# Token mix of a recurrent stage done once per chunk of four steps, with the mixing layer's products and gate later in the slot

## Chip, cores and metric

The kernel runs on one core of one Trainium2 chip. The metric is the device time of one execution in microseconds (us); of the kernel before there are three timed runs, and their median counts. The engines are TensorE (PE: matmuls; PEld: its weight loads), VectorE (DVE), ScalarE (ACT), GpSimd (POOL) and SyncE (SP, which issues the DMAs). Each engine runs its own program in order and waits on semaphores for the others.

## The reference

The input x has 64 sequences of 64 tokens with 256 channels. Four layers are applied one behind the other, each as x = x + ffn(cond(x)). The change lies in the second one and touches the third:

```python
x = x + _L0_ffn_ref(_L0_cond_ref(x, ...), ...)
x = x + _L1_ffn_ref(_L1_cond_ref(x, cond_1024, Wx, Wh, b), W_r, W_k, W_v, mu_r, mu_k)
x = x + _L2_ffn_ref(_L2_cond_ref(x, cond_1024, Wx, Wh, b), ...)
x = x + _L3_ffn_ref(_L3_cond_ref(cond_1024, x, ...), ...)

# _L1_cond_ref and _L2_cond_ref: an LSTM over the tokens
a = xw_t + prev_h @ Wh
next_c = sigmoid(a_f) * prev_c + sigmoid(a_i) * tanh(a_g)
next_h = sigmoid(a_o) * tanh(next_c)

# _L1_ffn_ref: the mixing layer, on the LSTM's output x
xr = mu_r * x + (1.0 - mu_r) * x_prev      # x_prev: the token before
xk = mu_k * x + (1.0 - mu_k) * x_prev
r = sigmoid(xr @ W_r.T)
k = square(relu(xk @ W_k.T))
out = r * (k @ W_v.T)
```

## The kernel before

Channels lie on the 128 partitions, in two blocks, and tokens of all 64 sequences on the free axis, so one time step of a layer is a tile of 128 x 128 (two blocks of 64 sequences). The first layer (`l0_*`) runs alone, then a wave of slots (`wave_pe`, `wave_act`, `wave_dve` and the wave's part on GpSimd), then the attention of the third layer (`l2_*`) and the last layer (`l3_*`).

In the wave 64 time steps are cut into 16 chunks of CT = 4 steps. Slot q works on five stages at once, each on another chunk (`stages`): X1, the input products of the first LSTM, on chunk q; S1, the four steps of the first LSTM, on chunk q-1; F, the mixing layer, and X2, the input products of the second LSTM, both on chunk q-2; S2, the four steps of the second LSTM, on chunk q-3. There are 19 slots: four written out, eleven in a loop, four written out again. All five stages are there in slots 3 to 15, all but X1 in slot 16; slot 17 has F, X2 and S2, and slot 2 has X1, S1, F and X2.

Within a slot every engine goes through the steps s = 0 to 3. On TensorE each step is: the recurrent products of layer 1 (`gates(0, ...)`, 48 small fp16 matmuls, L452), the units of `UNITS[2s]`, the recurrent products of layer 2 (`gates(1, ...)`), the units of `UNITS[2s+1]`. A unit is a group of matmuls into one PSUM bank; a triple such as ("X1", 1, 3) names the stage, its part, and the bank. X1 units are fp16 (L494), F and X2 units fp32 (L502). A unit waits until its bank's last user has been read (`wait_bank`). The first X2 unit of a chunk also waits for `x2_done`, which GpSimd signals when it has added the mixing layer's output to x (`residual`, L1678). The unit v of F waits for the square of k (`square`, L1649).

VectorE runs for each step `lstm(0, ...)`, the half step of layer 1, and then `lstm(1, ...)`, that of layer 2. A half step is: gate sums from PSUM (L620, twice), three instructions on the cell (L625, L628, L631), the new state (L636), and its two fp16 parts (L639 shi, L641 slo), which TensorE needs for the layer's next step. ScalarE does the gates' tanh (L563) and the cell's tanh (L568) in between, and reads the units' banks (L537, L546, L552). In step 2, between the two layers, VectorE also runs `gate_v` (L650): it multiplies the mixing layer's v with its gate, and GpSimd's `residual` waits for it.

GpSimd's order in a slot is: in step 0 `square`, in step 2 `residual` and then `halves` (L1687 to L1691: the next chunk of x split in two fp16 parts for X1), and in every step, behind these, `mix(c, s)`: five instructions on a 128 x 128 tile (L1663 to L1672), that make one step's columns of xk and xr. The units k and r of F wait for the four steps of a chunk.

Of the kernel before, what the change touches and what calls it, by code (L numbers as in the profile page):

```python
# [10 lines left out]
ALU = mybir.AluOpType  # L11
# [33 lines left out]
def build(nc, a, out):  # L45
    with ExitStack() as ctx:
# [337 lines left out]
        UNITS = [[("X1", 0, 0)], [("F", "k", 1)], [("F", "r", 2), ("X1", 1, 3)], [("F", "v", 0)],  # L384
                 [("X1", 2, 1)], [("X1", 3, 2)], [("X2", 0, 3), ("X2", 1, 0)], [("X2", 2, 1), ("X2", 3, 2)]]
# [53 lines left out]
        def wave_pe(pe):  # L439
# [24 lines left out]
            def unit(q, u):  # L464
# [5 lines left out]
                if stage_ in ("X1", "X2"):  # L470
                    l = int(stage_[1]) - 1
                    w, blocks, signal = wx[l], (2 * j, 2 * j + 1), f"{stage_}_done"
                    if j == 0 and l:
                        pe.wait_ge(sg("wx_ready"), 10)
                        pe.wait_ge(sg("x2_done"), c + 1)
                    elif j == 0:
                        pe.wait_ge(sg("wx_split"), 2)
                        pe.wait_ge(sg("x1_split"), c + 1)
                else:
                    w = {"k": wk, "r": wr, "v": wv}[j]  # L480
                    rhs = {"k": xk, "r": xr, "v": ksq}[j]
                    blocks, signal = (0, 1), f"{j}_done"
                    pe.wait_ge(sg({"k": "xk_mixed", "r": "xr_mixed", "v": "k_squared"}[j]),
                               (1 if j == "v" else CT) * (c + 1))
                    if first(c):
                        pe.wait_ge(sg("mub"), 2 * KB + 1)
# [100 lines left out]
        def wave_dve(dve):  # L587
# [65 lines left out]
            def slot(q):  # L653
                st = stages(q)
                for s in range(CT):
                    if st["S1"] is not None:
                        lstm(0, st["S1"], s)
                    if st["F"] is not None and s == 2:
                        gate_v(st["F"])
# [90 lines left out]
        def turn_copy(act, g):  # L750

            if g == 0:
                act.wait_ge(sg("xr_mixed"), T)
# [883 lines left out]
        def _(pool):  # L1637
# [13 lines left out]
            def mix(c, s):  # L1651


                t = CT * c + s
                flat = lambda x, u: x[:, :, bass.ds(u, 1), :].rearrange("p k a n -> p k (a n)")
                now, prev = flat(h1, t + 1), flat(h1, t)
                if s == 0 and not first(c):

                    pool.wait_ge(sg("k_done"), c)
                    pool.wait_ge(sg("r_done"), c)  # L1660
                pool.wait_ge(sg("state0"), t + 1)
                pool.nop(nofuse=True)
                pool.tensor_tensor(dms, now, prev, ALU.subtract).then_inc(sg("mix_own"), 1)  # L1663
                pool.wait_ge(sg("mix_own"), 3 * t + 1)
                pool.tensor_tensor(mk, dms, mub[:, 0], ALU.mult).then_inc(sg("mix_own"), 1)
                pool.tensor_tensor(mr, dms, mub[:, 1], ALU.mult).then_inc(sg("mix_own"), 1)
                pool.wait_ge(sg("mix_own"), 3 * t + 2)
                pool.nop(nofuse=True)
                pool.tensor_tensor(xk[:, :, s * N:(s + 1) * N], mk, prev, ALU.add).then_inc(sg("xk_mixed"), 1)
                pool.wait_ge(sg("mix_own"), 3 * t + 3)  # L1670
                pool.nop(nofuse=True)
                pool.tensor_tensor(xr[:, :, s * N:(s + 1) * N], mr, prev, ALU.add).then_inc(sg("xr_mixed"), 1)  # L1672
# [7 lines left out]
            def halves(c):  # L1680
# [119 lines left out]
```

## Time and profile before

| | us |
|---|---|
| timed runs, median (lowest, highest) of 3 | 1066.73 (1065.58, 1068.73) |
| the profiled execution, its own time | 1069.13 |
| its span in the trace | 1067.3 |
| PE busy | 907.3 (85%) |
| DVE busy | 774.4 (73%) |
| ACT busy | 522.9 (49%) |
| POOL busy | 366.8 (34%) |

The span is what the trace covers; 1.8 us of the execution lie around it. The busy shares are means over stages of different kinds. The wave lasts from about 129 to 676 us of the span. Rows of a timeline give start, duration (both in us), engine, line, operation and tiles, how many instructions were merged, and in brackets the idle time before them with the one that ended it. Times in it are counted from the span's start.

### The profile page before, as it was taken

The numbers are of one execution on the slowest core, as the hardware profiler recorded it, in microseconds if no ns is written. First come the engines' busy times: TensorE is split into PE (matmuls) and PEld (weight loads), VectorE is DVE, ScalarE is ACT, GpSimd is POOL, SyncE is SP. The second block draws the span as 40 slices with busy tenths as digits, with TensorE's granted clock in tenths as the row PEclk, the third lists the DMA queues.
The fourth block names the chain that finished last, engine by engine and source line by source line (L and its number), as shares of the span: only waits on it lengthen the run. The fifth ranks groups of instructions, "written<-read, shape, count | busy, mean of one in ns | idle before, by whom it ended". The sixth has DMA issues, their size and how long they took to land.

```text
span 1067.3 us, 29647 instructions
## 1 busy us (share of the span) xinstructions
PE 907.3 (85%) x10944; PEld 714.4 (67%) x10974; DVE 774.4 (73%) x2017; ACT 522.9 (49%) x1152; POOL 366.8 (34%) x647
## 2 busy tenths in 40 slices
PE   3999769998998989989899979869586788888886
PEld 2444358887877778877788866559254566666664
DVE  0565655887777777778778875587658588899885
ACT  0122244545545454544554544710498567777674
POOL 0000145543435434355344340006810034444443
PEclk8999989999999999999999999979698699999999
DMA  9110000000000000000000003100030001111111
GB/s 362 68 40 1 0 2 2 22 2 1 0 0 0 0 0 0 0 0 0 0 0 1 3 1 120 56 15 1 1 119 1 11 11 40 39 39 39 39 50 50
DMA packets 11977, 30.33 MB, mean 28 GB/s; under 512 B 1169, under 2 KB 9618, under 8 KB 10130
## 3 DMA queue, kind: packets, MB, share of 16 engines
q1 hardware_dynamic: 11922, 29.57, 7.5%
q8 instruction: 37, 0.61, 0.2%
q14 instruction: 18, 0.15, 0.0%
HBM read 21.18 MB, written 4.19 MB: 24 GB/s over the span
## 4 chain that ended last, share of the span: by engine, by line
PE 33%; DVE 29%; ACT 19%; issue 11%; DMA 3%; POOL 2%; DVEq 2%; ACTq 1%; SPq 0%; POOLq 0%
ACT area_s L563 6%; PE bank L502 5%; PE wide L1319 5%; DVE h L636 4%; DVE area_s L620 4%; PE wide L452 4%; ACT area_x L537 3%; ACT tc L568 3%; DVE shi L639 3%; DVE area_s L628 3%; DVE cel L631 3%; PE bank L208 3%; PE wide L805 2%; DMA area_x<-in_lowu 2%; POOL h L1084 2%
## 5 line engine op out<-in xcount | busy, mean ns | idle before, releaser
L563 ACT ACTIVATE area_s<-area_s 128x256 f32<-128x256 f32 x256 | 103.7, 417 | 215.7 <-DVE area_s L620 213.9
L452 PE MATMUL wide<-shi,area_h 128*128 128x64 f16 x4032 | 160.5, 194 | 20.4 <-DVE shi L639 18.8
L452 PEld LDWEIGHTS wide<-shi,area_h 128*128 128x128 f16 x4032 | 139.8, 98 | 43.6 <-DVE shi L639 37.0
L620 DVE SCALAR_TENSOR_TENSOR area_s<-wide,mx,area_x 128x256 f32<-128x256 f32 x252 | 111.0, 476 | 31.6 <-PE wide L452 20.6
L502 PE MATMUL bank<-res,area_w 128*128 (+1 forms) x512 | 118.3, 384 | 15.2 <-ACT area_x L537 11.8
L502 PEld LDWEIGHTS bank<-res,area_w 128*128 128x128 f32 x512 | 94.8, 190 | 28.9 <-issue 17.2
L636 DVE SCALAR_TENSOR_TENSOR h<-area_s,tc 128x128 f32 (+1 forms) x128 | 52.7, 412 | 69.6 <-ACT tc L568 69.6
L502 PE MATMUL bank<-area_s 128*128 128x256 f32 x384 | 94.1, 388 | 9.8 <-POOL area_s L1649 9.8
L494 PE MATMUL bank<-area_w 128*128 (+1 forms) x768 | 94.9, 275 | 8.8 <-ACT area_x L537 5.8
L452 PE MATMUL wide<-slo,area_h 128*128 128x64 f16 x2016 | 101.0, 194 | 0.0
L494 PEld LDWEIGHTS bank<-area_w 128*128 128x128 f16 x768 | 72.7, 99 | 21.2 <-issue 10.6
L502 PEld LDWEIGHTS bank<-area_s 128*128 128x128 f32 x384 | 69.2, 190 | 18.6 <-issue 10.9
L452 PEld LDWEIGHTS wide<-slo,area_h 128*128 128x128 f16 x2016 | 76.6, 98 | 0.9
L1649 POOL TENSOR_TENSOR area_s<-area_s 128x512 f32<-128x512 f32 x16 | 16.6, 1041 | 169.4 <-ACT area_s L546 169.4
L537 ACT ACTIVATE area_x<-bank,vec,invx 128x256 f32 (+1 forms) x128 | 64.6, 555 | 5.8 <-PE bank L494 5.8
L568 ACT ACTIVATE tc<-cel 128x128 f32<-128x128 f32 x128 | 39.7, 310 | 56.6 <-DVE cel L631 56.6
L628 DVE SCALAR_TENSOR_TENSOR area_s<-area_s,cel 128x128 f32<-128x128 f32 x128 | 55.7, 435 | 9.1 <-ACT area_s L563 3.1
L1567 POOL TENSOR_TENSOR area_x<-area_x,cond 128x128 f32<-128x128 f32 x64 | 29.3, 458 | 95.7 <-DVE area_x L1484 95.7
L625 DVE SCALAR_TENSOR_TENSOR area_s<-area_s 128x128 f32<-128x128 f32 x128 | 51.4, 401 | 10.4
L1319 PE MATMUL wide<-area_w,area_x 128*128 128x512 bf16 x226 | 55.3, 385 | 2.7 <-ACT area_x L1436 1.2
L631 DVE SCALAR_TENSOR_TENSOR cel<-area_s 128x128 f32<-128x128 f32 x128 | 51.0, 399 | 4.4
L641 DVE SCALAR_TENSOR_TENSOR slo<-h,shi 128x128 f16<-128x128 f16 (+1 forms) x128 | 49.8, 389 | 4.4
(223 smaller groups left out, 1869.6 us busy)
## 6 DMA issues: line engine op xcount, KB each, us to landing
res<-in_xt SPq DMA_DIRECT2D x2, 2048.0 KB, 14.0
area_x<-res SPq DMA_DIRECT2D x16, 256.0 KB, 2.5
out_xt<-h SPq DMA_DIRECT2D x16, 256.0 KB, 2.2
area_w<-in_wqkv SPq DMA_DIRECT2D x1, 3072.0 KB, 10.8
area_w<-in_wh SPq DMA_DIRECT2D x2, 1024.0 KB, 12.3
area_w<-in_wx SPq DMA_DIRECT2D x2, 1024.0 KB, 23.4
area_s<-in_wsm SPq DMA_DIRECT2D x1, 1024.0 KB, 5.4
area_x<-in_lowv SPq DMA_DIRECT2D x1, 1024.0 KB, 7.4
```

Of the source, the lines that this page charges most:

```text
L452: mm = pe.matmul(gps[l][half][:, b * N:(b + 1) * N], w[l][:, k, col], s_[l][:, k, :], start=(start and w is ws[0] and b == 0 and k == 0), ...
L494: mm = pe.matmul(bank[b][:, h * CC:(h + 1) * CC], w[:, k, m * P:(m + 1) * P], half(lo, k), start=(n == 0), stop=(n == 3 * KB - 1))
L502: mm = pe.matmul(bank[b][:, h * CC:(h + 1) * CC], w[:, k, m * P:(m + 1) * P], r_, start=(k == 0), stop=(k == KB - 1))
L537: act.activation(xw[l][:, bass.ds(par, 1), :, 2 * j + h, :], bank[b][:, h * CC:(h + 1) * CC].rearrange("p (a s n) -> p a s n", a=1, s=CT), ...
L563: act.activation(gat[l][:, v, :], pre[l][:, v, :], ACT.Tanh).then_inc(sg(f"tanh{ab}{l}"), 1)
L568: act.activation(tc[l][:], cel[l][:], ACT.Tanh, scale=0.5).then_inc(sg(f"tanhC{l}"), 1)
L620: dve.scalar_tensor_tensor(pre[l][:, v, :], gps[l][half][:, 0:PB // 2 * N].rearrange("p (b n) -> p b n", n=N), inv, xv[:, v, :], ALU.mult, ...
L625: dve.scalar_tensor_tensor(mi[l], g[:, 0:2, :], 1.0, g[:, 2:4, :], ALU.add, ALU.mult)\
L628: dve.scalar_tensor_tensor(mf[l], g[:, 4:6, :], 1.0, cel[l][:], ALU.add, ALU.mult)\
L631: dve.scalar_tensor_tensor(cel[l][:], mf[l], 0.5, mi[l], ALU.mult, ALU.add)\
L636: dve.scalar_tensor_tensor(ht, g[:, 6:8, :].rearrange("p k (a n) -> p k a n", a=1), 1.0, as4(tc[l]), ALU.add, ALU.mult).then_inc(sg(f"stat ...
L1319: mm = pe.matmul(dest[:, half * 512:half * 512 + 512], xqt[:, k, :], w[:, k, half * 512:half * 512 + 512], start=(k == 0), stop=(k == KB - 1))
```

## The change

GpSimd's mix is done once per chunk, on four steps at once: `mix(c)` behind everything else of the slot, five instructions on 128 x 512, in place in xk and xr. Its signals `xk_mixed` and `xr_mixed` count chunks instead of steps. The split of the next chunk (`halves`) moves to step 0, with a wait for the split before it; the square to step 2; the residual to step 3. On TensorE the units k and r go from steps 0 and 1 to step 1, v from step 1 to step 2, X1's second unit from step 1 to step 0, with other banks; the X2 units stay in step 3. On VectorE the gate goes from step 2 to step 3.

```diff
-        UNITS = [[("X1", 0, 0)], [("F", "k", 1)], [("F", "r", 2), ("X1", 1, 3)], [("F", "v", 0)],
-                 [("X1", 2, 1)], [("X1", 3, 2)], [("X2", 0, 3), ("X2", 1, 0)], [("X2", 2, 1), ("X2", 3, 2)]]
+        UNITS = [[("X1", 0, 0)], [("X1", 1, 3)], [("F", "k", 1)], [("F", "r", 2)],
+                 [("X1", 2, 3), ("F", "v", 0)], [("X1", 3, 1)], [("X2", 0, 2), ("X2", 1, 3)],
+                 [("X2", 2, 0), ("X2", 3, 1)]]
...
-                               (1 if j == "v" else CT) * (c + 1))
+                               c + 1)
...
-                    if st["F"] is not None and s == 2:
+                    if st["F"] is not None and s == 3:
                         gate_v(st["F"])
...
-                act.wait_ge(sg("xr_mixed"), T)
+                act.wait_ge(sg("xr_mixed"), NC)
...
+            def mix(c):
+                steps = lambda t: h1[:, :, bass.ds(t, CT), :].rearrange("p k t n -> p k (t n)")
+                now, prev = steps(CT * c + 1), steps(CT * c)
+                mu = lambda j: mub[:, j].unsqueeze(2).to_broadcast([P, KB, CT, N])
+                by_step = lambda x: x.rearrange("p k (s n) -> p k s n", n=N)
+                if not first(c):
                     pool.wait_ge(sg("k_done"), c)
                     pool.wait_ge(sg("r_done"), c)
+                pool.wait_ge(sg("state0"), CT * (c + 1))
                 pool.nop(nofuse=True)
+                pool.tensor_tensor(xr, now, prev, ALU.subtract).then_inc(sg("mix_own"), 1)
+                pool.wait_ge(sg("mix_own"), 3 * c + 1)
+                pool.tensor_tensor(by_step(xk), by_step(xr), mu(0), ALU.mult).then_inc(sg("mix_own"), 1)
+                pool.wait_ge(sg("mix_own"), 3 * c + 2)
                 pool.nop(nofuse=True)
+                pool.tensor_tensor(xk, xk, prev, ALU.add).then_inc(sg("xk_mixed"), 1)
+                pool.tensor_tensor(by_step(xr), by_step(xr), mu(1), ALU.mult).then_inc(sg("mix_own"), 1)
+                pool.wait_ge(sg("mix_own"), 3 * c + 3)
                 pool.nop(nofuse=True)
+                pool.tensor_tensor(xr, xr, prev, ALU.add).then_inc(sg("xr_mixed"), 1)
...
+                pool.wait_ge(sg("x1_split"), c)
+                pool.nop(nofuse=True)
                 pool.tensor_tensor(xscaled, x, scale, ALU.mult).then_inc(sg("x1_high"), 1)
...
                 for s in range(CT):
-                    if s == 0 and st["F"] is not None:
+                    if s == 2 and st["F"] is not None:
                         square(st["F"])
-                    if s == 2 and st["F"] is not None:
+                    if s == 3 and st["F"] is not None:
                         residual(st["F"])
-                    if s == 2 and st["X1"] is not None:
+                    if s == 0 and st["X1"] is not None:
                         if not isinstance(q, int) or q + 1 < NC:
                             halves(st["X1"] + 1)
-                    if st["S1"] is not None:
-                        mix(st["S1"], s)
+                if st["S1"] is not None:
+                    mix(st["S1"])
```

Lines below the units stand one further down in the changed kernel (L620 is L621 there, L650 is L651). In the rows of the order that follow, `area_s` holds the gates and the mixing layer's tiles, `area_w` and `area_h` the weights, `bank` and `wide` are PSUM, and the waits are in brackets.

VectorE in the loop, before: around the gate, the end of layer 1's half step of step 2 and the start of layer 2's.

```order
L639 TENSOR_SCALAR shi<-h 128x128 [waits state0]
L641 SCALAR_TENSOR_TENSOR slo<-h,shi 128x128 [waits s_hi0]
L650 SCALAR_TENSOR_TENSOR area_s<-area_s,bank 128x512 [waits x2_done,r_tanh,v_done]
L620 ISA [waits gatesA1]
L620 SCALAR_TENSOR_TENSOR area_s<-wide,mx,area_x 128x256
```

VectorE in the loop, changed: from the gate to the end of the loop.

```order
L651 SCALAR_TENSOR_TENSOR area_s<-area_s,bank 128x512 [waits x2_done,r_tanh,v_done]
L621 ISA [waits gatesA1]
L621 SCALAR_TENSOR_TENSOR area_s<-wide,mx,area_x 128x256
...
L626 SCALAR_TENSOR_TENSOR area_s<-area_s 128x128 [waits tanhA1]
L629 SCALAR_TENSOR_TENSOR area_s<-area_s,cel 128x128 [waits tanhB1]
...
L632 SCALAR_TENSOR_TENSOR cel<-area_s 128x128 [waits own1]
...
L640 TENSOR_SCALAR shi<-h 128x128 [waits state1]
L642 SCALAR_TENSOR_TENSOR slo<-h,shi 128x128 [waits s_hi1]
L414 REGISTER_ALU
L414 COMPARE_AND_BRANCH
```

The gate now stands ahead of the last half step of the slot, layer 2's of step 3; before, two more half steps followed that one.

TensorE in the loop, changed: step 3, from layer 1's recurrent products to layer 2's. Apart from the banks this is as before.

```order
L453 MATMUL wide<-shi,area_h 128x64 [waits s_hi0]
...
L503 ISA [waits x2_done,wx_ready,r_tanh]
L503 MATMUL bank<-res,area_w 128x256
...
L503 MATMUL bank<-res,area_w 128x256 [waits X1_read]
L503 MATMUL bank<-res,area_w 128x256 x3
L453 MATMUL wide<-shi,area_h 128x64 [waits s_hi1]
```

X2's first two units, with their wait for `x2_done`, stand ahead of layer 2's products, which wait for nothing but the layer's own state.

GpSimd in the loop, changed: the whole slot, without its register and wait rows.

```order
L1689 TENSOR_TENSOR area_w<-res,mx 128x512
...
L1690 TENSOR_TENSOR area_w<-res,mx 128x512
...
L1693 TENSOR_TENSOR area_w<-area_w 128x512
...
L1650 TENSOR_TENSOR area_s<-area_s 128x512 [waits v_done]
...
L1678 TENSOR_TENSOR res<-area_s,res 128x2x256
...
L1663 TENSOR_TENSOR area_s<-h 128x512
...
L1665 TENSOR_TENSOR area_s<-area_s,area_w 128x512 [waits mix_own]
...
L1668 TENSOR_TENSOR area_s<-area_s,h 128x512 [waits mix_own]
L1669 TENSOR_TENSOR area_s<-area_s,area_w 128x512
...
L1672 TENSOR_TENSOR area_s<-area_s,h 128x512 [waits mix_own]
```

Before, the slot began with the square and had five small mix instructions behind it, behind step 1, behind the split in step 2 and in step 3; now split, square, residual and the mix follow each other, and the mix of one slot is followed at once by the split of the next.

## Rows read from the trace of the kernel before

**Rows 1.** Timeline of VectorE in one steady slot: start, duration, what, [idle before].

```profile
411.54 0.88 DVE L620 SCALAR_TENSOR_TENSOR area_s<-wide,mx,area_x 128x256 f32<-128x256 f32 x2 [0.53 <-issue]
...
418.36 0.87 DVE L620 SCALAR_TENSOR_TENSOR area_s<-wide,mx,area_x 128x256 f32<-128x256 f32 x2
...
422.44 0.86 DVE L620 SCALAR_TENSOR_TENSOR area_s<-wide,mx,area_x 128x256 f32<-128x256 f32 x2
...
426.61 0.87 DVE L620 SCALAR_TENSOR_TENSOR area_s<-wide,mx,area_x 128x256 f32<-128x256 f32 x2
...
429.86 0.68 DVE L650 SCALAR_TENSOR_TENSOR area_s<-area_s,bank 128x512 f32<-128x512 f32 x1
430.45 0.87 DVE L620 SCALAR_TENSOR_TENSOR area_s<-wide,mx,area_x 128x256 f32<-128x256 f32 x2
...
432.11 1.12 DVE L628 SCALAR_TENSOR_TENSOR area_s<-area_s,cel 128x128 f32<-128x128 f32 x1
...
436.60 0.86 DVE L620 SCALAR_TENSOR_TENSOR area_s<-wide,mx,area_x 128x256 f32<-128x256 f32 x2
...
440.21 0.86 DVE L620 SCALAR_TENSOR_TENSOR area_s<-wide,mx,area_x 128x256 f32<-128x256 f32 x2
...
444.76 0.88 DVE L620 SCALAR_TENSOR_TENSOR area_s<-wide,mx,area_x 128x256 f32<-128x256 f32 x2 [0.53 <-issue]
```

**Rows 2.** Timeline of GpSimd in the same slot: square, residual, last instruction of the split.

```profile
420.33 1.04 POOL L1649 TENSOR_TENSOR area_s<-area_s 128x512 f32<-128x512 f32 x1 [11.57 <-ACT area_s L546]
...
430.77 1.27 POOL L1678 TENSOR_TENSOR res<-area_s,res 128x512 f32 x1 [4.82 <-DVE area_s L650]
...
434.38 1.16 POOL L1691 TENSOR_TENSOR area_w<-area_w 128x512 f32 x1 [0.24 <-POOL area_w L1688]
```

**Rows 3.** Line L620 in the whole run: duration in ns, min/median/max, first and last.

```profile
L620 DVE SCALAR_TENSOR_TENSOR area_s<-wide,mx,area_x x252: 467/476/486, 140.0 to 672.8; 128x256 f32<-128x256 f32 x126
```

**Rows 4.** Groups by line: one of the mix's five (busy us, mean ns, idle before).

```profile
L1666 POOL TENSOR_TENSOR cb<-area_w 128x128 f32<-128x128 f32 x64 | 31.3, 489 | 0.0
```

**Rows 5.** Timeline of TensorE, step 3 of the same slot, to the next slot's start.

```profile
432.31 3.72 PE L502 MATMUL bank<-res,area_w 128*128 x16 [1.07 <-ACT area_x L537]
436.13 0.64 PE L452 MATMUL wide<-shi,area_h 128*128 128x64 f16 x16
...
437.68 3.70 PE L502 MATMUL bank<-res,area_w 128*128 x16
441.21 0.63 PE L452 MATMUL wide<-shi,area_h 128*128 128x64 f16 x16
```

**Rows 6.** Timeline of VectorE in slot 1, a half step that waits for TensorE.

```profile
151.35 0.48 DVE L620 SCALAR_TENSOR_TENSOR area_s<-wide,mx,area_x 128x256 f32<-128x256 f32 x1 [0.50 <-PE wide L452]
```

**Rows 7.** Timeline of TensorE in slots 1 and 2, starts behind longer idle times.

```profile
138.53 1.03 PE L452 MATMUL wide<-shi,area_h 128*128 128x64 f16 x16 [2.69 <-DVE shi L639]
...
150.42 0.64 PE L452 MATMUL wide<-shi,area_h 128*128 128x64 f16 x16 [2.32 <-DVE shi L639]
...
154.73 0.64 PE L452 MATMUL wide<-shi,area_h 128*128 128x64 f16 x16 [2.73 <-DVE shi L639]
```

**Rows 8.** One steady slot: length, busy time by engine, then granted clock, DMA.

```profile
408.00:441.03 33.03, 29.94 (x489) 26.34 (x488) 25.83 (x65) 15.88 (x42) 14.22 (x25) 1.00 0.00 0
```

**Rows 9.** The same view of slices of slots 1 and 2.

```profile
138.00:140.00 2.00, 1.47 (x28) 1.47 (x29) 0.90 (x3) 0.80 (x2) 1.56 (x4) 0.58 0.00 0
140.00:142.00 2.00, 2.00 (x30) 1.79 (x28) 1.17 (x3) 0.58 (x2) 0.59 (x2) 0.56 0.03 8
...
156.00:158.00 2.00, 2.00 (x25) 1.69 (x23) 1.00 (x3) 0.83 (x2) 0.80 (x2) 0.50 0.00 0
```

**Rows 10.** Timeline of VectorE, from step 3 of slot 16 to step 3 of slot 17.

```profile
627.80 0.87 DVE L620 SCALAR_TENSOR_TENSOR area_s<-wide,mx,area_x 128x256 f32<-128x256 f32 x2
...
635.71 1.10 DVE L620 SCALAR_TENSOR_TENSOR area_s<-wide,mx,area_x 128x256 f32<-128x256 f32 x2 [0.72 <-PE wide L452]
...
651.63 0.48 DVE L620 SCALAR_TENSOR_TENSOR area_s<-wide,mx,area_x 128x256 f32<-128x256 f32 x1 [3.34 <-PE wide L452]
```

More of the change, by code:

```diff
@@ L1649, in square @@
                 pool.tensor_tensor(ksq[:], kact[:], kact[:], ALU.mult).then_inc(sg("k_squared"), 1)
[L1651 to L1657, printed above, removed]
+            def mix(c):
[4 more added lines that the diff above has]
+                if not first(c):
@@ L1659, in mix @@
                     pool.wait_ge(sg("k_done"), c)
                     pool.wait_ge(sg("r_done"), c)
-                pool.wait_ge(sg("state0"), t + 1)
+                pool.wait_ge(sg("state0"), CT * (c + 1))
                 pool.nop(nofuse=True)
[L1663 to L1666, printed above, removed]
@@ L1667, in mix @@
-                pool.wait_ge(sg("mix_own"), 3 * t + 2)
+                pool.tensor_tensor(xr, now, prev, ALU.subtract).then_inc(sg("mix_own"), 1)
+                pool.wait_ge(sg("mix_own"), 3 * c + 1)
+                pool.tensor_tensor(by_step(xk), by_step(xr), mu(0), ALU.mult).then_inc(sg("mix_own"), 1)
+                pool.wait_ge(sg("mix_own"), 3 * c + 2)
                 pool.nop(nofuse=True)
-                pool.tensor_tensor(xk[:, :, s * N:(s + 1) * N], mk, prev, ALU.add).then_inc(sg("xk_mixed"), 1)
@@ L1670, in mix @@
-                pool.wait_ge(sg("mix_own"), 3 * t + 3)
+                pool.tensor_tensor(xk, xk, prev, ALU.add).then_inc(sg("xk_mixed"), 1)
+                pool.tensor_tensor(by_step(xr), by_step(xr), mu(1), ALU.mult).then_inc(sg("mix_own"), 1)
+                pool.wait_ge(sg("mix_own"), 3 * c + 3)
                 pool.nop(nofuse=True)
-                pool.tensor_tensor(xr[:, :, s * N:(s + 1) * N], mr, prev, ALU.add).then_inc(sg("xr_mixed"), 1)
+                pool.tensor_tensor(xr, xr, prev, ALU.add).then_inc(sg("xr_mixed"), 1)
```

## Prediction

> **What bounds the kernel now.** I read the page first: a span of 1067.3 us, in the table above. TensorE has the largest share, but that says little about the wave of slots, which holds the change, so I went to the timeline of one engine at a time over one steady slot. On VectorE the line to follow is L620, the first instruction of each layer's step. Its starts [rows 1] give the rhythm: 411.54 and 418.36 (layer 1 and layer 2 of step 0 lie between them, 6.82 us, so 3.41 us for each), then 422.44, 426.61, 430.45, 436.60, 440.21 and 444.76. A whole slot is 444.76 - 411.54 = 33.22 us. Eight undisturbed half steps would be 8 x 3.41 = 27.3 us, so 5.9 us of a slot is delay. Where is it? VectorE waits for TensorE almost nowhere in that list (only the 0.53 us of loop overhead has a bracket). It is the two-input instructions of VectorE that become long: L628 takes 1.12 us at 432.11, while GpSimd runs its residual and split [rows 1, 2], and the half step around it takes 436.60 - 430.45 = 6.15 us. L620 itself, with one input in PSUM, never does: 467 to 486 ns over 252 executions [rows 3]. So the slot is a serial chain of VectorE, ScalarE and a short run of TensorE, stretched where GpSimd works, and TensorE keeps just ahead of it.
>
> **What the change takes away.** GpSimd's mix falls from 20 instructions of about 0.49 us a slot (64 of each line in the run, [rows 4]) to 5 of the size of the residual, the square and the split, 1.04 to 1.27 us [rows 2]: 9.8 us become 5 x 1.1 = 5.5 us. More important is where they lie: mix, residual and split leave steps 1 and 2, where the half steps took 4.08, 4.17, 3.84 and 6.15 us [rows 1], 18.24 in all. There only the square is left. I take 3.41 for three of them and 4.0 for the one that meets the square (its own row in the present order gives 4.08, with a bit of mix in it): 14.2 us, so **4.0 us less** a slot. Step 0 stays at 6.82.
>
> **What the change adds.** The gate of the mixing layer on VectorE (L650) moves from step 2 to step 3, behind layer 1's half step and ahead of layer 2's. The first product of the X2 input, which waits for the residual of the same chunk, keeps its place: on TensorE it stands in step 3, ahead of layer 2's gates. Now these two facts bite. Call the start of layer 1's L620 in step 3 time 0.
> - The gate can start at 429.86 - 426.61 = 3.25 [rows 1]. GpSimd's residual ends 430.77 + 1.27 - 429.86 = 2.18 later, at 5.43, and X2's product starts 432.31 - 429.86 = 2.45 after the gate, at 5.70 [rows 1, 2, 5].
> - Its 16 matmuls take 441.21 - 437.68 = 3.53 [rows 5]: 9.23. Only now come layer 2's gates, and L620 follows 151.35 - 150.42 = 0.93 behind their start [rows 6, 7]: 10.16, say 10.2.
> - Before, the same stretch was 440.21 - 436.60 = 3.61, because the residual had been released one whole half step earlier and X2 ran beside it. **6.6 us more** a slot. Everything queued behind X2's product on TensorE (layer 2's gates, X2's second half, the next slot's gates) goes with it, and VectorE stands still.
>
> From layer 2's L620 in step 3 to layer 1's in the next slot it was 444.76 - 440.21 = 4.55. Now the mix, at 5.43 behind the residual, costs nothing while VectorE stands still, but with a gap or two like the 0.24 in [rows 2] it ends at 11.2, and the next slot's split (3 x 1.1 + 0.24) at about 15.0. The two-input instructions of this half step begin about 0.95 after L620 starts (its own 0.87 and a short way through ScalarE), at 11.15. In the disturbed half step of the trace GpSimd lay on them from about 431.4 to 436.0, 4.6 us, and cost 6.15 - 3.41 = 2.74; here it lies on them for 3.85, so 2.3. That gives 3.41 + 2.3 + 0.53 = 6.25, and layer 1 starts its next slot at 16.45. From below this is bounded by TensorE: layer 2's gates (437.68 - 436.13 = 1.55), X2's second 3.53 and 0.93 put it at 15.25 at least.
>
> So without anything else a slot takes 16.45 + 6.82 + 14.2 = 37.5 us, 4.3 more; with the lower bound, 3.1 more.
>
> **TensorE's clock.** From the end of layer 1's gates in step 3 to X2 at 5.70 TensorE now idles for some 6 us in each slot (those gates end near time 0). In the present steady slot X2's own wait is the longest, 1.07 us [rows 5], and the granted clock is 1.00 [rows 8]. In the first slots there are three longer waits to compare [rows 7, 9]: after 2.69 us idle the next 16 matmuls took 1.03 us where they take 0.64, and the granted clock was 0.58 and 0.56 in the two slices from 138 to 142, that is 1.2 GHz for most of them; after 2.32 us it stayed at 2.4 GHz; after 2.73 it fell a little later, to 0.50 from 156 to 158. An idle of 6 us is beyond all of these, so I count on the drop. Its price: no row shows the X2 matmuls at 1.2 GHz, so it lies between 0 and their doubling, 3.5 us. I take the time lost in the two slices, 2.00 x 0.42 + 2.00 x 0.44 = 1.7 us, since the resumed work there had the same kind of start. Then layer 2's L620 is at 11.9, the split lies on less of its half step (2.15 us, 1.3 instead of 2.3), TensorE's floor becomes 16.95, and layer 1 restarts at 3.41 + 1.3 + 0.53 later, at 17.15: a slot of 38.2, **5.0 more**. The price of the clock is thus only 0.7 net. With 3.5 us TensorE is the bound, layer 1 restarts at 18.8, and a slot costs 6.7 more.
>
> The Trainium skill, page "TensorE: Matmul & The Clock Gate", section "HAM oscillation — how this bites in real kernels", says that a kernel whose bursts of matmuls are parted by waits can start every burst at the low clock, which speaks against this change. The rows above show it after two waits out of three. By the rule alone the sum below stands as it is; without it, it would be the 68 us of the first rival.
>
> **The sum.** Layer 2, the mixing layer and layer 1 overlap in 14 slots; the gate runs in 16, one for each chunk. Thirteen whole periods: 13 x 5.0 = 65. The step 3 of the last of the 14: from 627.80 to 635.71 [rows 10] it took 7.91. Outside the loop X2 starts at 5.5, ends with the clock at 10.7, layer 2's gates at 12.25, X2's second half at 15.8, next L620 16.8: +8.9. The slot after it has no layer 1; from 635.71 to 651.63 it took 15.92. There the square is waited for (L620 of its third step at 10.25), the gate starts at 13.7 behind it, X2 at 15.95 + 3.53 + 1.7, L620 at 22.1: +6.2. The first slots lose a residual's wait and gain a quieter start: 0 to 4, taken as 2. In all 65 + 8.9 + 6.2 + 2 = 82 us. On the profiled run, 1069.1 us (span 1067.3 and 1.8 around it), that is 1151; on the median of 1066.7, **1149 us**.
>
> Edits with no price: the product of the mixed k waits for the mix of a whole chunk, but that is ready near 9 and TensorE reaches it near 22; TensorE's wait for the square is covered by the X1 product ahead of it; the new banks wait for readings that end a step earlier; the split's new wait is for its own earlier result. If the stall of step 3 were gone, the mix would lie on layer 2's and layer 1's half steps and cost up to 4.
>
> **Rivals.**
> 1. The stall as above, but the clock holds: 13 x 4.3 + 7.2 + 4.5 + 0 = 68, 1135 us. For it: one wait of 2.32 us left the clock alone, and the two that hurt came at the start. Against it: 6 us is far longer. Chance 0.27.
> 2. The clock costs the full doubling: 13 x 6.7 + 10.8 + 8.1 + 4 = 110, 1177 us. Chance 0.13, as the slices above cost half of that.
> 3. The other side: X2 does not wait for this residual in time, and the relief of GpSimd decides. GpSimd's busy time is 14.2 us a slot now [rows 8], and 5.4 of delay (5.9 less the loop's 0.53) goes with it; with 4.3 less it would save 5.4 x 4.3 / 14.2 = 1.6 a slot, 14 x 1.6 = 23 us: 1044 us. It decides as soon as the wait of layer 2's gates in step 3 is under 1.6 us, that is, if X2 starts before 0.7. The code's order speaks against it: the gate stands behind layer 1's half step, which alone is 3.25. Chance 0.04.
> 4. The two balance, with less stretching at the turn of the slot than its lower bound: within 0.3%. Chance 0.03.
>
> **How the numbers follow.** The forecast with the clock has 0.53. A measurement of this kernel can tell some 0.3% from no change, 3 us. Faster 0.04, same 0.03, slower 0.93. The range runs from the lower bound of the turn without the clock, 13 x 3.1 + 7 + 4 = 51 (1118), to rival 2 (1177); I widen the lower end to 1115, since the price of the turn is the softest term.
>
> **What would show it.** In the profile after: L620 of layer 2 in step 3 idle for some 6 to 8 us with TensorE's gates as its releaser, 14 times; X2's first product waiting about 6 us for the residual; half steps of 3.4 us in steps 1 and 2; L1672 gone from step 1; the granted clock under 1.00 in slices around X2. A slot of 37 to 39 us. It is wrong if X2's first product starts within 2 us of layer 1's gates, or if VectorE's half steps of steps 1 and 2 stay at 4 us.

## The result, and the profile after

| | before | after |
|---|---|---|
| median of 4 runs, us | 1066.15 (1065.45 to 1068.73) | 1155.73 (1153.8 to 1161.13) |
| ratio, 95% interval | | 1.0844 [1.0801, 1.0886] |
| profiled execution, its own time (span), us | 1069.13 (1067.3) | 1154.65 (1152.9) |
| mean granted clock | 0.960 | 0.917 |

The changed kernel is 89.6 us slower by the medians, 85.6 by the two spans. The forecast was 1149 in a range of 1115 to 1177. Of the page: GpSimd and VectorE have less to do than before, TensorE seems to have more, and one group of matmuls now has idle time ahead of it that it didn't have.

```profile
PE 922.3 (80%) x10944; PEld 733.4 (64%) x10974; DVE 723.1 (63%) x2017; ACT 523.8 (45%) x1152; POOL 324.8 (28%) x407
L503 PE MATMUL bank<-res,area_w 128*128 (+1 forms) x512 | 145.3, 447 | 103.4 <-POOL res L1678 103.4
```

VectorE fell from 774.4 to 723.1 us for the same 2017 instructions: fewer of them are lengthened beside GpSimd. The 512 matmuls of X2 (L503, L502 before) take 145 us, and TensorE stood idle for 103.4 us ahead of them, all of it put down to GpSimd's residual.

One steady slot on VectorE, the same line as in [rows 1], from step 3 (440.04) to step 3 of the next slot (477.59):

```profile
440.04 0.87 DVE L621 SCALAR_TENSOR_TENSOR area_s<-wide,mx,area_x 128x256 f32<-128x256 f32 x2
...
443.41 0.68 DVE L651 SCALAR_TENSOR_TENSOR area_s<-area_s,bank 128x512 f32<-128x512 f32 x1
451.86 0.48 DVE L621 SCALAR_TENSOR_TENSOR area_s<-wide,mx,area_x 128x256 f32<-128x256 f32 x1 [7.77 <-PE wide L453]
...
457.02 0.96 DVE L621 SCALAR_TENSOR_TENSOR area_s<-wide,mx,area_x 128x256 f32<-128x256 f32 x2 [0.53 <-PE wide L453]
...
463.93 0.87 DVE L621 SCALAR_TENSOR_TENSOR area_s<-wide,mx,area_x 128x256 f32<-128x256 f32 x2
...
477.59 0.87 DVE L621 SCALAR_TENSOR_TENSOR area_s<-wide,mx,area_x 128x256 f32<-128x256 f32 x2
```

The half steps of steps 1 and 2 now take 477.59 - 463.93 = 13.66 us, where they took 18.24. Against that stands the bracket at 451.86: VectorE idles for 7.77 us (7.76 to 8.54 in all 14 slots of this kind), and TensorE's gates of layer 2 end it. A slot takes 37.55 us, where it took 33.0 on the mean of eleven (33.22 in [rows 1]). What TensorE waits for there is in its own timeline, and in GpSimd's:

```profile
445.86 5.15 PE L503 MATMUL bank<-res,area_w 128*128 x16 [6.87 <-POOL res L1678]
450.84 0.63 PE L453 MATMUL wide<-shi,area_h 128*128 128x64 f16 x16
```

```profile
444.32 1.26 POOL L1678 TENSOR_TENSOR res<-area_s,res 128x512 f32 x1 [11.55 <-DVE area_s L651]
...
450.94 1.27 POOL L1672 TENSOR_TENSOR area_s<-area_s,h 128x512 f32<-128x512 f32 x1
452.17 1.04 POOL L1689 TENSOR_TENSOR area_w<-res,mx 128x512 f32<-128x512 f32 x1
```

The chain reads: gate 443.41, residual 444.32, X2's first half 445.86, layer 2's gates 450.84, VectorE again 451.86. The mix, from 445.54 on, lies in VectorE's idle time nearly to its end at 452.21; the split behind it lies on the next half step, which takes 457.02 - 451.86 = 5.16 us. X2's first 16 matmuls last 450.84 - 445.86 = 4.98 us until the gates follow, where 3.53 were read before, for the second 16 [rows 5]. The windows view says why; its last numbers are granted clock, DMA share and GB/s, and its first pair TensorE's busy time and count:

```profile
442.00:444.00 2.00, 0.00 (x0) 0.00 (x0) 1.33 (x5) 0.47 (x2) 0.00 (x0) 0.50 0.00 0
...
446.00:448.00 2.00, 2.00 (x5) 1.64 (x6) 0.00 (x0) 0.00 (x0) 1.92 (x2) 0.50 0.00 0
448.00:450.00 2.00, 2.00 (x9) 1.67 (x9) 0.00 (x0) 0.00 (x0) 1.85 (x3) 0.80 0.00 0
```

The clock falls to 0.50 (1.2 GHz) while TensorE is idle and comes back to 2.4 GHz only while X2's first half runs, in the last of these slices. The same for the whole span, by the starts of layer 1's L620 or L621 in step 3, and by the last one of the wave:

| stretch | before, us | after, us | difference | forecast |
|---|---|---|---|---|
| span's start to slot 3 | 205.73 | 214.19 | +8.5 | +2 |
| eleven periods to slot 14 | 363.00 | 413.61 | +50.6 (4.6 each) | +55 |
| two periods, to slots 15 and 16 | 59.07 | 73.27 | +14.2 (7.1 each) | +10 |
| slot 16 to slot 17 | 7.91 | 17.53 | +9.6 | +8.9 |
| slot 17 | 15.92 | 21.84 | +5.9 | +6.2 |
| from there to the wave's last | 21.20 | 21.20 | 0 | 0 |
| behind the wave | 394.47 | 391.26 | -3.2 | 0 |
| sum | 1067.3 | 1152.9 | +85.6 | +82 |

The points of before that [rows 3, 10] don't hold, and those of after (the wave's last starts at 761.64):

```profile
205.73 0.86 DVE L620 SCALAR_TENSOR_TENSOR area_s<-wide,mx,area_x 128x256 f32<-128x256 f32 x2
...
568.73 0.86 DVE L620 SCALAR_TENSOR_TENSOR area_s<-wide,mx,area_x 128x256 f32<-128x256 f32 x2
```

```profile
214.19 0.87 DVE L621 SCALAR_TENSOR_TENSOR area_s<-wide,mx,area_x 128x256 f32<-128x256 f32 x2
...
627.80 0.87 DVE L621 SCALAR_TENSOR_TENSOR area_s<-wide,mx,area_x 128x256 f32<-128x256 f32 x2
...
701.07 0.87 DVE L621 SCALAR_TENSOR_TENSOR area_s<-wide,mx,area_x 128x256 f32<-128x256 f32 x2
...
718.60 0.95 DVE L621 SCALAR_TENSOR_TENSOR area_s<-wide,mx,area_x 128x256 f32<-128x256 f32 x2 [0.96 <-ACT area_x L538]
...
740.44 0.48 DVE L621 SCALAR_TENSOR_TENSOR area_s<-wide,mx,area_x 128x256 f32<-128x256 f32 x1 [7.67 <-PE wide L453]
```

### The profile page after: what moved, and what is told of

It reads as the page before. It is cut to its first block, busy times and chain, and to the rows that moved or that the text cites. A ratio compares the mean times of both kernels' runs of the same rounds, so it can differ in the third digit from the quotient of the medians.

```text
span 1152.9 us, 29135 instructions
## 1 busy us (share of the span) xinstructions
PE 922.3 (80%) x10944; PEld 733.4 (64%) x10974; DVE 723.1 (63%) x2017; ACT 523.8 (45%) x1152; POOL 324.8 (28%) x407
## 4 chain that ended last, share of the span: by engine, by line
PE 37%; DVE 25%; ACT 18%; issue 10%; POOL 4%; DMA 2%; DVEq 2%; ACTq 1%; SPq 0%; POOLq 0%
PE bank L503 10%; DVE area_s L621 5%; ACT area_s L564 5%; ACT area_x L538 5%; PE wide L1320 4%; PE wide L453 4%; DVE h L637 4%; ACT tc L569 3%; PE bank L208 3%; DVE shi L640 2%; PE wide L806 2%; POOL res L1678 2%; POOL h L1085 2%; DMA area_x<-in_lowu 2%; DVE cel L632 1%
## 5 line engine op out<-in xcount | busy, mean ns | idle before, releaser
L503 PE MATMUL bank<-res,area_w 128*128 (+1 forms) x512 | 145.3, 447 | 103.4 <-POOL res L1678 103.4
L621 DVE SCALAR_TENSOR_TENSOR area_s<-wide,mx,area_x 128x256 f32<-128x256 f32 x252 | 113.8, 480 | 164.0 <-PE wide L453 157.3
L503 PEld LDWEIGHTS bank<-res,area_w 128*128 128x128 f32 x512 | 114.3, 229 | 124.7 <-issue 105.5
L453 PEld LDWEIGHTS wide<-shi,area_h 128*128 128x128 f16 x4032 | 143.8, 98 | 27.2 <-DVE shi L640 15.7
L503 PE MATMUL bank<-area_s 128*128 128x256 f32 x384 | 94.2, 388 | 2.8 <-POOL area_s L1650 2.8
L637 DVE SCALAR_TENSOR_TENSOR h<-area_s,tc 128x128 f32 (+1 forms) x128 | 47.2, 369 | 68.2 <-ACT tc L569 68.2
L503 PEld LDWEIGHTS bank<-area_s 128*128 128x128 f32 x384 | 69.3, 190 | 13.6 <-issue 6.1
L1678 POOL TENSOR_TENSOR res<-area_s,res 128x512 f32 (+1 forms) x16 | 20.2, 1262 | 178.4 <-DVE area_s L651 178.4
L538 ACT ACTIVATE area_x<-bank,vec 128x256 f32 (+1 forms) x128 | 52.1, 476 | 13.8 <-PE bank L503 13.8
L629 DVE SCALAR_TENSOR_TENSOR area_s<-area_s,cel 128x128 f32<-128x128 f32 x128 | 44.4, 347 | 18.5 <-ACT area_s L564 10.1
L1577 POOL TENSOR_SCALAR area_x<-area_x 128x512 f32<-128x512 f32 x64 | 44.4, 696 | 3.0
## 6 DMA issues: line engine op xcount, KB each, us to landing
res<-in_xt SPq DMA_DIRECT2D x2, 2048.0 KB, 13.9
```

The costliest lines, as they stand in the source:

```text
L453: mm = pe.matmul(gps[l][half][:, b * N:(b + 1) * N], w[l][:, k, col], s_[l][:, k, :], start=(start and w is ws[0] and b == 0 and k == 0), ...
L503: mm = pe.matmul(bank[b][:, h * CC:(h + 1) * CC], w[:, k, m * P:(m + 1) * P], r_, start=(k == 0), stop=(k == KB - 1))
L538: act.activation(xw[l][:, bass.ds(par, 1), :, 2 * j + h, :], bank[b][:, h * CC:(h + 1) * CC].rearrange("p (a s n) -> p a s n", a=1, s=CT), ...
L621: dve.scalar_tensor_tensor(pre[l][:, v, :], gps[l][half][:, 0:PB // 2 * N].rearrange("p (b n) -> p b n", n=N), inv, xv[:, v, :], ALU.mult, ...
L629: dve.scalar_tensor_tensor(mf[l], g[:, 4:6, :], 1.0, cel[l][:], ALU.add, ALU.mult)\
L637: dve.scalar_tensor_tensor(ht, g[:, 6:8, :].rearrange("p k (a n) -> p k a n", a=1), 1.0, as4(tc[l]), ALU.add, ALU.mult).then_inc(sg(f"stat ...
```

## The experiments

The theory is that the loss is a queue: X2 stands ahead of layer 2's gates on TensorE and waits for a residual that comes one step later than before, that is two half steps of VectorE; the low clock is a second cost of the same wait. The rivals are the merged mix, which lies in one lump on VectorE's work, and the order of the units. Each run was timed in three rounds beside the kernel before.

**1. The gate and the residual back in step 2, all else as changed.** The first of the two edited lines, on VectorE (the one ahead of `residual` on GpSimd is edited alike):

```diff
-                    if st["F"] is not None and s == 3:
+                    if st["F"] is not None and s == 2:
                         gate_v(st["F"])
```

> The changed kernel with two things put back: VectorE's gate and GpSimd's residual stand in step 2 again; the merged mix, the split in step 0 and the new order of TensorE's units stay. If the stall of step 3 is the cause: X2's first product no longer waits some 7 us, layer 2's L621 in step 3 follows layer 1's by about 3.6 us, and a slot costs 6.9 + 2.3 (split on layer 1's step 0) + 15.0 (steps 1 and 2 with gate and residual) + 3.6 + 6.7 (mix on layer 2's step 3) = 34.5 us, 1.5 more than the kernel before: about 1087 us, between 1066 and 1100. If the merged mix or the new unit order is what makes it slow: above 1120 us.

Measured: 1079.88 us (1076.12 to 1080.95), ratio 1.0121 [1.0095, 1.0147]. So 76 of the 89.6 us are the late gate and residual. X2 and VectorE no longer wait for either, and a slot takes 33.25 us (from gate to gate, 404.42 to 437.67; 34.5 was expected). But it isn't shorter than before, since mix and split now lie on the turn of the slot, from layer 2's L621 of step 3 to layer 1's in the next slot. VectorE, from layer 2 in step 3 to layer 2 in step 0 of the next slot:

```profile
411.94 0.87 DVE L621 SCALAR_TENSOR_TENSOR area_s<-wide,mx,area_x 128x256 f32<-128x256 f32 x2
...
419.69 0.86 DVE L621 SCALAR_TENSOR_TENSOR area_s<-wide,mx,area_x 128x256 f32<-128x256 f32 x2
...
423.99 0.88 DVE L621 SCALAR_TENSOR_TENSOR area_s<-wide,mx,area_x 128x256 f32<-128x256 f32 x2
```

The turn takes 419.69 - 411.94 = 7.75 us instead of 4.55 [rows 1], and the half step behind it 4.30 instead of 3.4: +4.1 together, which takes back what steps 1 and 2 gained. The 14 us that remain over the kernel before are mostly outside the loop.

**2. The late gate and residual alone, in the kernel before.** The same two lines, edited the other way.

> The kernel before with only the gate and the residual moved to step 3; mix per step, split, square and units as before. If the stall is the cause, it is here in full: 6.6 us and 1.5 for the clock in step 3, about 0.7 more at the turn of the slot, less some 2 us that gate and residual no longer cost in step 2: 6.5 a slot and about 15 at both ends, 1171 us, between 1150 and 1185. If the merged mix is the cause, it stays at 1066.

Measured: 1191.18 us (1189.64 to 1193.11), ratio 1.1178 [1.1155, 1.12], above the range expected. The stall is there without any other part of the change. TensorE, then VectorE:

```profile
420.17 5.38 PE L502 MATMUL bank<-res,area_w 128*128 x16 [8.20 <-POOL res L1678]
```

```profile
426.40 0.48 DVE L620 SCALAR_TENSOR_TENSOR area_s<-wide,mx,area_x 128x256 f32<-128x256 f32 x1 [8.11 <-PE wide L452]
```

A slot takes 40.9 us here, 7.9 more than before; in the changed kernel the same stall costs 37.55 - 33.25 = 4.3 more than in run 1. The stretch with the stall itself grew by as much in both (layer 2's L620 of step 3 at 12.16 instead of 3.61 us behind layer 1's here, 11.82 instead of 3.37 there). The difference is cover: in the changed kernel the mix lies in VectorE's idle time and the turn takes 5.16 us, where run 1 has mix and split on it and takes 7.75; here the square, the split and two of the mixes stay on steps 1 and 2. I had set the price of the stall alone too low because I took it as one number, without what it hides.

**3. The merged mix alone, in the kernel before.** `mix(c)` with its signals, and the split's new wait; units, square, gate and residual as before.

```diff
-                    if st["S1"] is not None:
-                        mix(st["S1"], s)
+                if st["S1"] is not None:
+                    mix(st["S1"])
```

> The kernel before with the mix done once per chunk behind the slot's steps (and the split's wait for the split before it); gate, residual, split, square and units stay where they were. If GpSimd's long instructions hold VectorE about as much per microsecond as the short ones (0.3 to 0.5): steps 1 lose 0.8 us, the turn of the slot gains 2 to 3 with 6.4 us of mix on it, net 0 to +1.5 a slot: 1064 to 1088 us. If only GpSimd's busy time counts (6.4 instead of 9.8 us a slot): about 1.3 less a slot, 1048 us. Above 1100 the merge itself would be a cause of the slowdown.

Measured: 1093.86 us (1092.71 to 1097.42), ratio 1.0265 [1.0233, 1.0298]: a loss of 28, above the range expected (up to 22) and below the 1100 us from which I would have called the merge a cause. So it is a smaller cost of its own. A slot takes 34.9 us. Here is VectorE in the turn of the slot, with GpSimd beside it:

```profile
415.38 0.87 DVE L620 SCALAR_TENSOR_TENSOR area_s<-wide,mx,area_x 128x256 f32<-128x256 f32 x2
...
416.73 1.37 DVE L628 SCALAR_TENSOR_TENSOR area_s<-area_s,cel 128x128 f32<-128x128 f32 x1
418.13 1.39 DVE L631 SCALAR_TENSOR_TENSOR cel<-area_s 128x128 f32<-128x128 f32 x1
...
420.83 1.31 DVE L639 TENSOR_SCALAR shi<-h 128x128 f16 x1
...
422.99 0.88 DVE L620 SCALAR_TENSOR_TENSOR area_s<-wide,mx,area_x 128x256 f32<-128x256 f32 x2 [0.53 <-issue]
```

```profile
416.67 1.28 POOL L1664 TENSOR_TENSOR area_s<-area_s,area_w 128x512 f32<-128x512 f32 x1
418.11 1.26 POOL L1667 TENSOR_TENSOR area_s<-area_s,h 128x512 f32<-128x512 f32 x1 [0.16 <-POOL area_s L1664]
...
420.79 1.26 POOL L1671 TENSOR_TENSOR area_s<-area_s,h 128x512 f32<-128x512 f32 x1
```

L628, L631 and L639 take 0.29, 0.29 and 0.23 us undisturbed. Each now lasts 1.3 to 1.4, and ends some 0.1 us behind the end of one of GpSimd's instructions of 1.3 us. Beside the small mix of the kernel before, L628 and L631 took 0.48 and 0.50, the length of one of its instructions [rows 4]:

```profile
423.79 0.48 DVE L628 SCALAR_TENSOR_TENSOR area_s<-area_s,cel 128x128 f32<-128x128 f32 x1
424.31 0.50 DVE L631 SCALAR_TENSOR_TENSOR cel<-area_s 128x128 f32<-128x128 f32 x1
```

So in these rows an instruction of VectorE that begins beside one of GpSimd's lasts until that one ends: where both begin together about one whole GpSimd instruction, whatever its own size. Five long instructions in one half step then cost more (turn 7.61 instead of 4.55, +3.06) than twenty short ones over a slot gave back (steps 1 and 2: 17.1 instead of 18.2), although GpSimd's work is less. The Trainium skill, page "SBUF — State Buffer", section "Who interferes with whom", says that a VectorE instruction with two SBUF inputs contends with a GpSimd instruction that reads SBUF, that the pair of ports they share is an exclusive lock, that issue order decides who blocks, and that an instruction with at most one SBUF input outside the two-port modes is not touched. The rows agree for two of them: 1.37 against 1.28 us for L628, while L620, with one input in PSUM, keeps 0.87 for its two at 415.38. L639 has one input and is held all the same; in which mode it runs, no row shows.

**4. The changed kernel with the mix of single steps.** The diff of run 3 turned round, with the old body of `mix`, on the changed kernel.

> The changed kernel with the mix done per step again; everything else as changed. If the merge helps under the stall, because it lies in the time in which VectorE stands still: three of the four small mixes come back on steps 0 to 2 at about 0.5 us each and the split at the turn comes earlier: 0.5 to 1.5 more a slot, 1160 to 1178 us. If the merge is what costs: below 1140.

Measured: 1232.26 us (1231.04 to 1234.5), ratio 1.1561 [1.153, 1.1593], far above the range: I had missed a dependence. The small mix of step 0 overwrites xr, so it waits until the unit r of the chunk before is done, and r now runs in step 1. GpSimd works in order, so the square behind the mix comes late (423.81), and v behind that. GpSimd, then TensorE:

```profile
419.15 0.46 POOL L1664 TENSOR_TENSOR area_w<-h 128x128 f32 x1 [17.14 <-PE bank L503]
```

```profile
425.04 3.75 PE L503 MATMUL bank<-area_s 128*128 128x256 f32 x8 [3.59 <-POOL area_s L1650]
...
440.04 5.81 PE L503 MATMUL bank<-res,area_w 128*128 x16 [6.24 <-POOL res L1679]
```

There are two stalls in a slot instead of one. The run says nothing on the price of the merge by itself; it says that the new order of units needs the merged mix. By the other three the change splits into +28 (merge alone), -14 (units, split and square, 1093.86 to 1079.88) and +76 (gate and residual). These parts hold for this order only: with gate and residual first it is +125 (run 2), and -35 for all the rest together.

**5. Is it the clock? Filler for TensorE.** 48 matmuls into the bank that X2 is about to use, ahead of its wait; X2 overwrites them.

```diff
                         pe.wait_ge(sg("wx_ready"), 10)
+                        for _ in range(48):
+                            pe.matmul(bank[b][:, 0:CC], whi[0][:, 0, 0:P], whi[0][:, 1, 0:CC],
+                                      start=True, stop=True)
                         pe.wait_ge(sg("x2_done"), c + 1)
```

> The changed kernel with 48 matmuls more (256 columns, fp16, into X2's bank, which X2 then overwrites) ahead of X2's wait for the residual, about 5.2 us of work in TensorE's 6.9 us gap. If the idle time is why the clock falls: granted clock near 1.00 in the whole slot, X2's first 16 matmuls in 3.5 us instead of 5.0, and 0.5 to 1.45 us less in 16 slots: 1133 to 1148 us. If the clock does not hang on that gap: 1156 us and X2's 5.0 us stay.

Measured: 1145.6 us (1142.7 to 1148.25), ratio 1.0756 [1.0734, 1.0777]; mean clock 0.967. The clock keeps 1.00 in the slot, and X2 takes 3.55 us until layer 2's gates. TensorE, then VectorE, which had its gate at 398.96:

```profile
401.30 3.72 PE L506 MATMUL bank<-res,area_w 128*128 x16 [1.51 <-POOL res L1681]
```

```profile
405.87 0.48 DVE L624 SCALAR_TENSOR_TENSOR area_s<-wide,mx,area_x 128x256 f32<-128x256 f32 x1 [6.23 <-PE wide L453]
...
412.51 0.88 DVE L624 SCALAR_TENSOR_TENSOR area_s<-wide,mx,area_x 128x256 f32<-128x256 f32 x2 [0.53 <-issue]
```

The stall is 6.23 instead of 7.77 us, but the half step behind it takes 412.51 - 405.87 = 6.64 instead of 5.16: VectorE is back earlier and meets more of the mix and the split. A slot of the loop takes 37.40 instead of 37.55. So most of the 10 us won lie outside the loop, and in it the low clock costs 0.15 us a slot, though it lengthens X2 by 1.4.

**6. X2 behind layer 2's gates.** All four units of X2 in the last place of the slot, in the changed kernel.

```diff
-                 [("X1", 2, 3), ("F", "v", 0)], [("X1", 3, 1)], [("X2", 0, 2), ("X2", 1, 3)],
-                 [("X2", 2, 0), ("X2", 3, 1)]]
+                 [("X1", 2, 3), ("F", "v", 0)], [("X1", 3, 1)], [],
+                 [("X2", 0, 2), ("X2", 1, 3), ("X2", 2, 0), ("X2", 3, 1)]]
```

> The changed kernel with X2's first two units put behind layer 2's products of step 3 instead of ahead of them; the gate stays in step 3. If the stall works through TensorE's order: layer 2's L621 starts about 4.1 us behind layer 1's and not 11.8, and the next slot's first L621 is bounded by the whole X2 ahead of it: 5.8 + 7.1 + 0.95 = 13.9 us without and 15.3 with a fall of the clock, where the changed kernel has 17.0. A slot falls by 3.1 or 1.7 us, some 15 times: 1110 to 1130 us. If GpSimd's long instructions are the cause, it stays at 1156.

Measured: 1147.89 us (1147.77 to 1149.81), ratio 1.0774 [1.0755, 1.0794]. The wait of layer 2 is gone (L621 at 403.10, 3.96 behind layer 1), yet the slot takes 37.5 as before: the next slot's gates now stand behind 32 matmuls that take 10 us. TensorE, VectorE, and one window, with the granted clock third last:

```profile
404.96 10.06 PE L503 MATMUL bank<-res,area_w 128*128 x32 [4.43 <-POOL res L1678]
```

```profile
415.94 1.11 DVE L621 SCALAR_TENSOR_TENSOR area_s<-wide,mx,area_x 128x256 f32<-128x256 f32 x2 [5.54 <-PE wide L453]
```

```profile
408.00:410.00 2.00, 2.00 (x6) 1.56 (x6) 1.97 (x2) 0.84 (x2) 1.99 (x2) 0.50 0.00 0
```

From layer 1's L621 in step 3 to the next slot's it is 16.8 us, where I had expected 13.9, or 15.3 with the clock falling, and the gain is 8 us instead of 26 to 46. Whether the clock ate it, run 7 tells.

**7. Run 6 with filler**, 36 matmuls in the place of run 5's 48.

> X2's units behind layer 2's products of step 3, as in the run before that did so, and 36 filler matmuls ahead of X2's wait, about 3.9 us of work in the 4.4 us gap. If the low clock is what gave that run's gain back (there X2's 32 matmuls took 9.9 us): they take 7.1 us, the next slot's first L621 stands about 13.9 us behind layer 1's of step 3 and not 16.8, GpSimd's split takes about 1 us of it back, and a slot falls by 1.5 to 2.5 us: 1112 to 1130 us. If something else holds that L621: about 1146 us.

Measured: 1116.58 us (1115.27 to 1116.76), ratio 1.0463 [1.0444, 1.0482]; mean clock 0.961. TensorE, then VectorE:

```profile
426.99 7.17 PE L506 MATMUL bank<-res,area_w 128*128 x32 [0.39 <-POOL res L1681]
```

```profile
425.25 0.87 DVE L624 SCALAR_TENSOR_TENSOR area_s<-wide,mx,area_x 128x256 f32<-128x256 f32 x2
...
435.08 1.11 DVE L624 SCALAR_TENSOR_TENSOR area_s<-wide,mx,area_x 128x256 f32<-128x256 f32 x2 [2.54 <-PE wide L453]
```

Half a microsecond of idle time instead of 4.4, 7.2 us instead of 10, a slot of 34.95 instead of 37.55. So the same low clock that was worth 0.15 us a slot in run 5 is worth 2.6 here, where nothing else fills VectorE's wait. The rest of a slot's loss, 34.95 against 33.0, stands in this place: 2.54 us of idle time, and ahead of it the half step that mix and split lengthen. X2's 32 matmuls have nowhere to run but between the residual and the next slot; that this is why the rest stays is read from the order, no run tried it.

**8. A version that beats both.** If GpSimd's long instructions lengthen VectorE's short ones, the split's two multiplications are worth moving to ScalarE, which is busy for 49% of the span and adds no such instruction. In the kernel before, with nothing of the change; `scaled_x` is called behind layer 1's cell tanh of step 2, and GpSimd keeps the subtraction:

```diff
+                act.activation(xscaled, x, ACT.Identity, scale=mx[:, 18:19]).then_inc(sg("x1_high"), 1)
+                act.activation(xs[:, bass.ds(c % 2, 1), 0].rearrange("p a k x -> p (a k) x"), x,
+                               ACT.Identity, scale=mx[:, 18:19]).then_inc(sg("x1_high"), 1)
...
-                pool.tensor_tensor(xscaled, x, scale, ALU.mult).then_inc(sg("x1_high"), 1)
-                pool.tensor_tensor(buf(0), x, scale, ALU.mult).then_inc(sg("x1_high"), 1)
```

> The kernel before, but the two multiplications of the split (two of GpSimd's three instructions of it) run on ScalarE, behind the cell's tanh of layer 1 in step 2; GpSimd keeps the subtraction. If what stretches VectorE's steps is GpSimd's time on them: 2.2 us less of it in the half step that takes 6.15 us, at 0.6 a microsecond 1.3 less a slot, 1048 us, between 1044 and 1058. If ScalarE's 1.2 us more lie on the chain, it gives that back: 1066 or more.

Measured: 1052.43 us (1050.02 to 1052.74), ratio 0.9863 [0.9837, 0.989], within the range expected and 13 us below the kernel before beside it. The disturbed half step, 6.15 us in [rows 1], takes 427.49 - 422.37 = 5.12, and a slot 435.63 - 403.64 = 31.99:

```profile
403.64 0.88 DVE L638 SCALAR_TENSOR_TENSOR area_s<-wide,mx,area_x 128x256 f32<-128x256 f32 x2 [0.53 <-issue]
...
422.37 0.87 DVE L638 SCALAR_TENSOR_TENSOR area_s<-wide,mx,area_x 128x256 f32<-128x256 f32 x2
427.49 0.86 DVE L638 SCALAR_TENSOR_TENSOR area_s<-wide,mx,area_x 128x256 f32<-128x256 f32 x2
...
435.63 0.88 DVE L638 SCALAR_TENSOR_TENSOR area_s<-wide,mx,area_x 128x256 f32<-128x256 f32 x2 [0.53 <-issue]
```

The same edit on top of run 1 was not tried.

## Why the prediction was right, and where its sizes were off

The direction and the mechanism held: a residual released later, X2 waiting for it in front of layer 2's gates, the clock falling in the gap. Measured from layer 1's L621 in step 3, forecast in brackets: gate 3.37 (3.25), X2 5.82 (5.70), layer 2's gates 10.80 (10.93), layer 2's L621 11.82 (11.9), layer 1's next slot 16.98 (17.15). Step 0 then took 6.91 (6.82). The gate moved by two half steps, layer 2's of step 2 and layer 1's of step 3, where the prediction speaks of one; its times do not hang on that. Runs 1 and 2 show that the late gate and residual are the cause. The terms of the sum were less good than the sum:

- **The first slots, +2 forecast, +8.5 measured: the step that failed.** I set the price of a residual's wait against a quieter start and took 2, without working out either. Slot 2 has F and X2 too, and as layer 2 doesn't run there, all 32 matmuls of X2 stand in one piece behind the residual, start at the low clock (0.50 from 183 to 189 us), and have the next slot's gates behind them. The two kernels, TensorE and then VectorE in each:

```profile
173.67 7.14 PE L502 MATMUL bank<-res,area_w 128*128 128x256 f32 x32 [0.86 <-POOL res L1678]
```

```profile
172.15 0.48 DVE L620 SCALAR_TENSOR_TENSOR area_s<-wide,mx,area_x 128x256 f32<-128x256 f32 x1
...
181.63 1.10 DVE L620 SCALAR_TENSOR_TENSOR area_s<-wide,mx,area_x 128x256 f32<-128x256 f32 x2 [3.57 <-PE wide L452]
```

```profile
183.63 9.98 PE L503 MATMUL bank<-res,area_w 128*128 128x256 f32 x32 [5.14 <-POOL res L1678]
```

```profile
177.83 0.48 DVE L621 SCALAR_TENSOR_TENSOR area_s<-wide,mx,area_x 128x256 f32<-128x256 f32 x1 [2.21 <-PE wide L453]
...
194.43 1.10 DVE L621 SCALAR_TENSOR_TENSOR area_s<-wide,mx,area_x 128x256 f32<-128x256 f32 x2 [12.36 <-PE wide L453]
```

  From layer 1's last step of slot 2 to slot 3 that makes 194.43 - 177.83 = 16.6 us instead of 181.63 - 172.15 = 9.5, +7.1. The slots ahead of it run 5.7 us later, and slot 3 takes 4.3 back. Those 5.7 are not the late residual: the same point of slot 2 lies at 172.23 with that alone (run 2), at 170.83 with the merge alone (run 3), and at 178.80 in run 1, where only gate and residual are put back. So they come from the rest of the change, the new order of units, split and square beside the merged mix, which I had given no price there; which of them it is stays open.
- **Steps 1 and 2: 13.66 us, forecast 14.2.** The gain was 4.6 us a slot instead of 4.0; the half step with the square took 3.67, not 4.0.
- **A loop slot: +4.6, forecast +5.0.** That is the 0.6 us of the line above, less 0.2, as the slot of [rows 1] that I took is longer than the mean one, 33.22 instead of 33.0.
- **Slots 15 and 16: +7.1 each, forecast +5.0.** I let thirteen periods be alike. There is no split in these two, as no chunk follows. In the kernel before that had saved 2 us on the half step that [rows 1] show disturbed (4.16 and 4.15 instead of 6.15), and the turn took 3.98 and 3.81 instead of 4.55 (0.53 of that is the loop's edge, which slots outside the loop don't have). In the changed kernel the turn without a split still takes 4.90 and 5.02 us, where it took 5.16 with one, and TensorE's gates end it, so its slots only shrink to 36.6.
- **The clock.** X2 was lengthened by 4.98 - 3.53 = 1.45 us (forecast 1.7, from slices of other work). The net price, forecast 0.7 a slot, was 0.15 in run 5. The rule of the Trainium skill that I had weighed (page "TensorE: Matmul & The Clock Gate", section "HAM oscillation — how this bites in real kernels": bursts parted by waits each start at the low clock) is borne out in the steady slot shown, with 0.50 in the slices at 442 and 446, and by the mean clock of ten loop slots, 0.91 (251.89 to 627.80) where it was 1.00 (238.16 to 568.73).

- **The mix's price.** Five instructions of 1.26 to 1.3 us, not 1.1; on the path only where the stall doesn't hide them. I had scaled GpSimd's cost by how long it lies on VectorE. Run 3 shows that the length of its single instructions counts, and rival 3, which let the delay fall with GpSimd's busy time, has the wrong rule: less busy time, 28 us more.
- **"Up to 4" for the mix without the stall** was measured as 4.1 (run 1).
- **Behind the wave, -3.2, forecast 0.** No instruction there is changed. Run 1 took 393.75 and run 8 391.1 from the wave's last to the end, so this much varies between single executions that run the same instructions there. Why was not tried.

The sum came out within 4 us of the spans' difference partly by luck, as the errors have both signs: 6.5 too little in the first slots and 4 in slots 15 and 16, against 4.4 too much in the eleven periods and the 3.2 behind the wave. Against rival 1 (no fall of the clock) the traces decide at once; rival 2 (full doubling) is out as the clock came back within X2's first half.

## What to carry to other kernels

When a producer is moved later in a slot, look at what stands behind its consumer in that engine's queue: X2 could have waited, layer 2's gates could not, and moving the gate and residual back (run 1) was worth 76 us. Moving X2 behind those gates instead (run 6) gave 8, as the next slot's gates then stood behind it. Merging GpSimd's small instructions saved GpSimd's time here, not that of VectorE beside it: what counted was how many VectorE instructions on the chain met it, and how long one GpSimd instruction was. And price a stall together with what it hides: the same stall cost 7.9 us a slot in run 2 and 4.3 in the changed kernel, the same low clock 0.15 in run 5 and 2.6 in run 7.

## What the runs showed of the hardware that I had not expected

- VectorE's fp16 copy of the state (L639, one input) was lengthened from 0.23 to 1.31 us beside GpSimd, as the instructions with two inputs were.
- What it costs the same matmuls to start at the low clock: 4.98 instead of 3.55 us for X2's first 16 (after, run 5), 10.06 instead of 7.17 for all 32 (runs 6 and 7), where I had expected anything between nothing and a doubling.
